# A row shift for the softmax: one wide matmul after a spread on VectorE, or one narrow matmul per head after a copy on ScalarE

**Trace summary.** One profiled execution on the slowest core, in us unless ns is written; L12 is line 12 of the kernel. 1 busy time (PEld: TensorE's weight loads), 2 busy tenths in 40 slices (PEclk: granted clock), 3 DMA queues, 4 the chain that ended last, 5 costly groups with the idle time before them and its releaser, 6 DMA issues.

```text
span 957.8 us, 31030 instructions
## 1 busy us (share of the span) xinstructions
PE 902.2 (94%) x12628; PEld 797.1 (83%) x12628; DVE 696.8 (73%) x1388; ACT 603.0 (63%) x1319; POOL 694.4 (72%) x552
## 2 busy tenths in 40 slices
PE   3699999999999999999999999999999999999883
PEld 3578888888898888889888888988888888888773
DVE  1367878778777877877787787778778777877652
ACT  2466666666676666666666666666666666666542
POOL 1257877877887777787777778777777877777664
PEclk9799999999999999999999999999999999999998
DMA  5011022212112112211221220122112012111101
GB/s 154 34 46 42 28 67 66 65 56 66 37 39 66 66 57 64 66 30 47 66 66 55 66 66 27 50 66 66 55 66 64 23 55 66 66 55 34 35 24 34
DMA packets 33272, 52.54 MB, mean 55 GB/s; under 512 B 2912, under 2 KB 20832, under 8 KB 33248
## 3 DMA queue, kind: packets, MB, share of 16 engines
q1 hardware_dynamic: 33248, 52.19, 17.1%
HBM read 35.40 MB, written 16.78 MB: 54 GB/s over the span
## 4 chain that ended last, share of the span: by engine, by line
PE 88%; DVE 6%; issue 2%; POOL 2%; ACT 1%; DMA 0%; POOLq 0%; SPq 0%; DVEq 0%; ACTq 0%
PE f_ps L288 39%; PE a_ps L419 9%; PE s_ps L364 7%; PE o_ps L400 7%; PE a_ps L403 6%; PE f_ps L331 5%; PE s_ps L383 5%; PE a_ps L413 3%; DVE OT_lo L716 2%; PE s_ps L377 2%; PE f_ps L322 2%; PE f_ps L315 2%; PE s_ps L370 1%; DVE shiftsT L706 1%; DVE neg_max L691 1%
## 5 line engine op out<-in xcount | busy, mean ns | idle before, releaser
L845 POOL TENSOR_TENSOR probs<-probs,adj_clip 128x512 f32<-128x512 f32 x256 | 339.9, 1359 | 175.0 <-ACT probs L548 174.0
L691 DVE TENSOR_REDUCE neg_max<-s_ps 128x4 f32<-128x512 f32 x256 | 160.8, 680 | 24.0 <-PE s_ps L364 24.0
L548 ACT ACTIVATE probs<-s_ps 128x512 f32<-128x512 f32 x256 | 135.6, 603 | 42.0 <-PE s_ps L383 42.0
L400 PE MATMUL o_ps<-probs,V 128*32 128x128 f32 x2048 | 106.6, 280 | 8.2 <-DVE scaled L737 5.7
L403 PE MATMUL a_ps<-probs,ones 128*32 128x128 f32 x2048 | 104.8, 276 | 0.0
L684 DVE SCALAR_TENSOR_TENSOR x1T<-f_ps,cols,xT_in 128x512 f32<-128x512 f32 x64 | 47.7, 746 | 73.3 <-PE f_ps L331 73.3
L852 POOL TENSOR_TENSOR out_gamma<-scaled,rows 128x512 f32<-128x512 f32 x64 | 82.2, 1284 | 17.0 <-DVE scaled L737 7.9
L529 ACT ACTIVATE OT_hi<-OT 128x512 fp32r<-128x512 f32 x64 | 40.4, 631 | 81.0 <-DVE OT L711 81.0
L825 POOL TENSOR_TENSOR xT_lo<-xT_in,xT_hi 128x512 fp32r<-128x512 f32 x64 | 80.4, 1277 | 9.8 <-ACT xT_hi L499 9.8
L724 DVE BATCH_NORM_STATS2 stats<-a_ps 128x6 f32<-128x256 f32 x128 | 48.5, 421 | 53.5 <-PE a_ps L419 53.5
L716 DVE TENSOR_TENSOR OT_lo<-OT,OT_hi 128x512 fp32r<-128x512 f32 x64 | 70.1, 1096 | 23.2 <-ACT OT_hi L529 23.0
(11 more groups left out here) (101 smaller groups left out, 2605.7 us busy)
## 6 DMA issues: line engine op xcount, KB each, us to landing
xT_in<-in_xT SPq DMA_DIRECT2D x32, 512.0 KB, 4.3
out<-out_sb SPq DMA_DIRECT2D x64, 256.0 KB, 2.2
adj_in<-in_adj SPq DMA_DIRECT2D x32, 256.0 KB, 2.9
adjT_in<-in_adjT SPq DMA_DIRECT2D x32, 256.0 KB, 2.7
w_in<-in_wT SPq DMA_DIRECT2D x1, 1024.0 KB, 8.2
fcw_nat<-in_fc_w SPq DMA_DIRECT2D x1, 256.0 KB, 2.6
fcw_in<-in_fc_wT SPq DMA_DIRECT2D x1, 256.0 KB, 3.0
rows<-in_row_vectors SPq DMA_DIRECT2D x1, 256.0 KB, 8.3
```

The source lines that it names most:

```text
L400: mm(o_ps[r * DK:(r + 1) * DK, n], V[:, S * p + s, f0:f0 + DK], probs[:, r, s, o, :], start=True, stop=True)
L548: fn(probs[:, r, :, :, :], s_ps[r][:, :], ACT.Exp).then_inc(exp_ready, 1)
L691: v.tensor_reduce(neg_max[:, r, :], s_ps[r][:, :].rearrange("p (j n) -> p j n", j=S * C), AX_X, ALU.max, negate=True).then_inc(max_ready, 1)
L845: g_.tensor_tensor(probs[:, r, :, :, :], probs[:, r, :, :, :], adj_clip[:, S * p:S * (p + 1), :].unsqueeze(2).to_broadcast([P, S, C, N]), ...
```

**Starting point.**

| | before |
|---|---|
| median of 3 runs | 960.96 us |
| the profiled execution, its span | 959.7 us, 957.8 us |
| granted TensorE clock, mean | 0.985 of full |
| TensorE busy | 902.2 us (94%) |
| VectorE busy | 696.8 us (73%) |
| GpSimd busy | 694.4 us (72%) |
| ScalarE busy | 603.0 us (63%) |
| share of TensorE in the chain that ended last | 88% |

**Task.**

```python
    x = _L0_gnn_ref(x, adj, ...)          # graph attention, first layer
    ...
        q = (x @ Wq.T + bq).reshape(b, n, H, DK).transpose(0, 2, 1, 3)
        k = (x @ Wk.T + bk).reshape(b, n, H, DK).transpose(0, 2, 1, 3)
        v = (x @ Wv.T + bv).reshape(b, n, H, DK).transpose(0, 2, 1, 3)
        logits = jnp.einsum('bhqd,bhkd->bhqk', q, k) / np.sqrt(DK)
        logits = logits + jnp.log(jnp.clip(adj, ADJ_MIN, None))[:, None, :, :]
        attn = jax.nn.softmax(logits, axis=-1)
        out = jnp.einsum('bhqk,bhkd->bhqd', attn, v)
        out = out.transpose(0, 2, 1, 3).reshape(b, n, d)
        out = out @ Wo.T + bo
        return _layer_norm(x + out, gamma, beta)
```

**Change tried.** Each partition holds, after the transpose, the shift of one (row group, half, block) in 128 columns. Before, VectorE multiplied this 128x128 block with a one-column selection, spread to 128x512, and one matmul of 512 columns per row group added it to the whole bank, with ones as the weights. After, ScalarE copies the 128x128 block as it is, and the selection lies in the weights: four matmuls of 128 columns per row group, each with weights of its own (`select[q, j, :]`) and each just ahead of the float32 matmul for the same block. The copy is in ScalarE's order after `copy_attenT` for a group's first pair, and first in the next iteration for its second. `clip_adj` of VectorE moves ahead of `lower_OT`.

```diff
-        ones_r = sbr("ones_r", P)
+        select = sbr("select", 4, P)
...
-        shiftsT = sbr("shiftsT", S * C, N)
+        shiftsT = sbr("shiftsT", N)
...
             def shifted_scores(k, p):
                 pe.wait_ge(shiftsT_ready, nth(k, p) + 1)
-                for r in range(R):
-                    q = slice(r * DK, (r + 1) * DK)
-                    mm(s_ps[r][:, :], ones_r[q, :], shiftsT[q, :, :], start=True, stop=False)
                 for s in range(S):
                     for o in range(C):
                         j = s * C + o
                         for r in range(R):
                             q = slice(r * DK, (r + 1) * DK)
+                            mm(s_ps[r][:, j * N:(j + 1) * N], select[q, j, :], shiftsT[q, :], start=True, stop=False)
+                        for r in range(R):
+                            q = slice(r * DK, (r + 1) * DK)
                             last = mm(s_ps[r][:, j * N:(j + 1) * N], KT[q, o, S * p + s, :], QT[q, o, S * p + s, :],
-                                      start=False, stop=(j == S * C - 1))
+                                      start=False, stop=True)
...
+            def copy_shiftsT(k, p):
+                act.wait_ge(shiftsT_filled, nth(k, p) + 1)
+                fn(shiftsT[:, :], s_ps[0][:, 0:N], ACT.Copy).then_inc(shiftsT_ready, 1)
...
             def iteration(t):                       # ScalarE
                 if (t + -1).exists():
+                    copy_shiftsT(t + -1, 1)
                     invert_sums(t + -1, 0)
...
                 if (t + 1).exists():
                     copy_attenT(t + 1)
+                if t.exists():
+                    copy_shiftsT(t, 0)
                 if (t + -1).exists():
                     upper_OT(t + -1, 1)
...
-            def spread_shiftsT(k, p):               # VectorE
-                dve.wait_ge(shiftsT_filled, nth(k, p) + 1)
-                v.tensor_tensor(shiftsT[:, :, :], s_ps[0][:, 0:N].unsqueeze(1).to_broadcast([P, S * C, N]),
-                                select_col[:, :].unsqueeze(2).to_broadcast([P, S * C, N]), ALU.mult).then_inc(shiftsT_ready, 1)
...
                 if t.exists():
-                    spread_shiftsT(t, 0)
+                    clip_adj(t)
                 if (t + -1).exists():
                     lower_OT(t + -1, 1)
-                if t.exists():
-                    clip_adj(t)
...
-                v.tensor_copy(ones_r[:, :], ones[:, 0:1].to_broadcast([P, P])).then_inc(weights_split, 1)
+                v.tensor_copy(select[:, :, :], select_col[:, :].unsqueeze(2).to_broadcast([P, S * C, P])).then_inc(weights_split, 1)
```

More of the change, by code:

```diff
@@ L741, in iteration @@
             def iteration(t):
-                if (t + -1).exists():
-                    spread_shiftsT(t + -1, 1)
                 if (t + 1).exists():
```

**Effect.** New time over old: 1.0118, so slower.

The changed kernel takes 971.07 us (median, 970.92 to 974.68) against 961.0 us before: 1.0118 times as long, with an interval of 1.0088 to 1.0149. It is 10 us slower, by these medians.

What follows compares the result with a forecast made beforehand. The prediction took TensorE to bound the kernel: 961 us before, plus 16 us for narrow shift matmuls, less 3 us of waits, gave 974 us, with a range of 965 to 998 us.

Steps and rivals of the forecast that it cites:

- TensorE bounds the kernel and the 44 us of VectorE are off the path: Whole kernel: TensorE is 88% of the chain that ended last; removing VectorE's 64 spreads of 0.69 us shortens no path.
- The narrow matmuls add 0.2 to 0.32 us a pair, 16 us in all: TensorE's shift matmuls: 16 narrow for four wide add 13 to 20 us over 64 pairs, taken as 16 us.
- The upper end: Shift matmuls of a pair: 16 at 0.034 us each take 0.55 us against 0.23 us, 0.32 us more.
- The lower end: Shift matmuls of a pair: an estimate with shorter passes for float32r gives about 0.2 us more.
- About 3 us of waits come back, as `OT_lo` comes earlier: TensorE's waits for OT_lo, 6.2 us over the whole span: about 3 us expected back.
- Slower way: Shift matmuls: 128-column float32r costs as much as two-pass float32, 16 take 1.1 us, 0.87 more per pair; about 1014 us.
- Faster way: Shift matmuls: overlap across four row groups makes 16 take the four wide ones' 0.23 us; only waits return, about 957 us.

Runs made afterwards that it cites:

- run 14: Not a run's label: the loop body is run 14 times in the changed kernel with each 128-column shift matmul cut into two of 64; 1064.74 us.

**Why the prediction was nearly right, and where its terms were off.**

The main cause of the slowdown: TensorE bounds the kernel, and it takes small matmuls of 32 rows in rounds of four, one for each group of rows, each with its own weight load. A round takes 0.11 us, whether the matmuls have 64 or 128 columns, and four of 512 columns take 0.23 us. So the 16 shift matmuls of 128 columns cost 0.44 us a pair of samples, 0.0275 us each, where four of 512 columns cost 0.23 us. With 64 pairs that is 0.21 x 64 = 13.4 us; over the loop the trace shows 11.9 us, because some of TensorE's waits change with it, and the part outside the loop got 1.1 us shorter. The kernel went from 961.0 to 971.07 us. With these matmuls alone, and the spread left on VectorE, it took 972.85 us; with the copy on ScalarE alone and the wide matmul kept, 962.77 us.

Point by point:

- *TensorE bounds the kernel and the 44 us of VectorE are off the path.* It held for the time as a whole. The spread on VectorE took 0.69 us and the copy on ScalarE takes 0.28 us, but the kernel with only that side changed is not faster than before (ratio 1.0014, 1.0 to 1.0027). Some waits of TensorE did go with the spread: the transpose's weight load waited 0.9 us for the shifts in that kernel, against 3.8 us before. A longer wait for `OT_lo` took that up.
- *The narrow matmuls add 0.2 to 0.32 us a pair, 16 us in all.* The mechanism, more work on TensorE for more matmuls, was right and the size too large. The upper end divided the 1.10 us of a stretch of 32 float32 score records by 32, 0.034 us each. But 0.22 us of that stretch are paid once, whatever is in it. Within a stretch a float32 record takes 0.0275 us (eight in 0.22 us), and a narrow float32r matmul the same (four in 0.11 us). The type made no difference to the price of a record. So 16 cost 0.44 us, not 0.55, and the change 0.21 us a pair. The lower end, 0.2 us, was near that, but it was given without its working, as an estimate with shorter passes for float32r, and no run shows passes shorter than float32's at 128 columns. That it was near is luck as far as the record shows.
- *About 3 us of waits come back, as `OT_lo` comes earlier.* Too large as well: TensorE's wait for `OT_lo` fell from 6.2 to 4.9 us and the one for the shifts from 1.8 to 1.0 us, about 2 us together. Of the 6.2 us, 4.7 us lay behind 900 us, where the last groups run out, and stayed 4.7 us; only 1.5 us lay in the loop. These fell because the longer stretch of shifts and scores covers them: with the narrow matmuls alone, and nothing changed on VectorE and ScalarE, the wait for `OT_lo` was 4.5 us. The step that failed is that `OT_lo` would come earlier because VectorE has less to do. In the timelines it ends 0.55 us after GpSimd's `xT_lo`, with the spread and without it, and two `xT_lo` in a row became 0.19 us longer once `adj_clip` ran beside them. With the wide matmul kept, TensorE waited 8.0 us for `OT_lo` between 60 and 900 us, against 1.5 us before.
- The two misses have opposite signs, so 974 us came out 3 us above the measured 971.07. That the sum was close is partly their cancelling.
- *Slower way: a narrow float32r matmul costs as much as a float32 one of two passes, about 1014 us.* It did not happen: each shows as one record, not two, and 16 cost 0.44 us instead of 1.1.
- *Faster way: they overlap across the row groups so well that 16 cost no more than the four wide ones, about 957 us.* They do overlap, four at a time, with starts 3 ns apart. But a round of four doesn't get shorter than 0.11 us, so four rounds take 0.44 us and not 0.23. Cut to 64 columns, 32 of them cost 0.88 us, twice as much as 16. With all 16 ahead of the scores, and with the 16 issued row group after row group, the stretch stayed at 1.54 and 1.57 us.

The Trainium skill's page "TensorE: Matmul & The Clock Gate", section "Back-to-back issue gap", has an issue floor of about 25 ns for a matmul of 1 to 64 columns. The 27.5 ns here come close to it in number but are not that floor: matmuls of 64 and of 128 columns start 3 ns apart within a round, and 27.5 ns is a quarter of the 0.11 us from round to round. Here the measurement decides.

What stays open: what sets the 0.11 us. It is not the columns that stream, as 64 and 128 cost the same. Every matmul of these runs loads 128 columns of weights, so a load by itself and the rest were not separated. With two shift matmuls of 256 columns per row group the stretch was 1.33 us, as with one of 512, but the kernel took 964.35 us (ratio 1.0036, 1.0024 to 1.0049). A stop of 1.7 us at the end of the loop is one part in the profiled run; the rest of the 3.1 us has no cause shown. That `adj_clip` beside `xT_lo` is what makes `OT_lo` late is read from the traces; no run changed that order alone.

**What to carry to other kernels.**

Where TensorE bounds a kernel with small tiled matmuls, count rounds before columns: here 0.11 us for each weight load and matmul of a row group, four groups side by side. One wide matmul over a prepared operand beats several narrow ones unless each fills its round; two of 256 columns per group in place of one of 512 left the stretch at 1.33 us, four of 128 made it 1.54. Relief for an engine off the path, here 0.4 us a pair of copy instead of spread, buys little, and moving an operation to where GpSimd works beside it can cost (`adj_clip` took 0.95 us there instead of 0.42, and held GpSimd up by 0.19 us). Price one more instruction by the step between instructions inside a stretch, or by the difference of two stretches, not by a stretch divided by its count: 1.10 us / 32 gave 0.034 us where the step was 0.0275. And before counting on a wait to come back, look where it lies: most of it may be in the run-out, as here 4.7 of 6.2 us.

**What the runs showed of the hardware beyond that.**

A slightly larger loop body can cost far more than its work. Cutting the narrow matmuls once more, into 64 columns each, took TensorE from 13396 to 14420 matmul records, 8% more, and the kernel from 971.07 to 1064.74 us. Of those 94 us, 0.44 x 64 = 28 us are the matmuls. The rest comes together with instruction fetches: the instruction queue moved 139 packets and 2.28 MB instead of 20 and 0.33 MB. TensorE stopped at two places of the loop for 23.9 and 22.7 us in all, up to 3.1 us at a time; the changed kernel has 4.6 us at the first and nothing at the second. Its granted clock over the run fell from 0.983 to 0.966 of full as well. The page "Runtime: NRT & Kernel Launch" of the Trainium skill, section "Instruction fetch mechanics", says that instruction memory is refilled in blocks of 16 KiB and that a taken branch to code outside the current window waits for a DMA. The trace agrees with the block size (2.28 MB / 139 = 16.4 KB). Each stop comes 13 times in a loop run 14 times, which fits fetches that begin anew with every pass; no run changed the branch itself.

Also not expected: an `OT_lo` of 0.69 us took 1.6 us beside GpSimd's `xT_lo` and ended 0.55 us after it in both timelines read, before the change and with the copy alone, so neither its own duration nor its start told when it would be done. The Trainium skill's page "GPSIMD Engine Reference", section "Specifications", says that GpSimd shares its SBUF interfaces with VectorE, with contention from VectorE's instructions with two SBUF inputs; `OT_lo` is one, and the trace agrees.

Weights also load while matmuls run on the same rows. In the kernel before, the wide shift matmuls of all four row groups start at 514.14 us and occupy TensorE for 0.23 us. The weight loads of the scores begin already 0.10 us after them:

```profile
514.24 1.10 PEld L383 LDWEIGHTS s_ps<-QT,KT 32*128 32x128 f32 x32
```

The Trainium skill, page "TensorE: Matmul & The Clock Gate", section "The mechanism", says that a weight load overlaps matmuls in flight only on other rows. The trace doesn't agree for this stream: at 514.24 us all four groups of rows are in use. And four weight loads and matmuls in a row on the same 32 rows cost hardly more than in turns (a stretch of 1.57 against 1.54 us).
